# Cross-attention with a quantised feed-forward layer: later loads of the FFN and projection weights, value weights first, and a new order of work on every engine

## The chip, the cores and the metric

The kernel runs on the 8 cores of one Trainium2 chip. Each core computes 512 tokens by itself; the cores exchange nothing. The metric is the device time in microseconds of the slowest core.

## The reference

Inputs are x (2 x 2048 x 512), a context (2 x 128 x 512), a mask over the 128 context positions, four 512 x 512 attention weights, and a 512 x 512 feed-forward (FFN) weight with a bias. All arithmetic is in 32 bits.

```
x = x + xattn(layernorm(x), ctx)          # 16 heads of width 32, 128 keys, masked softmax, then @ W_O
x = x + ffn(layernorm(x))
# ffn: both x and weight go through a block quantisation along the inner axis, blocks of 32:
#   scale = max(max|block| / 7.5, 1e-30); q = nearest value on the FP6 E2M3 grid of block / scale
#   xd = q * scale;  the same for the weight: wd
#   out = xd @ wd.T + bias
```

## The kernel before

A core has 4 token tiles of 128 x 512. The 16 heads lie in 4 chunks of 4 heads. There is one pass: layer norm, query products, row maxima, scores, exponentials, weighing of the values, projection, second layer norm, quantisation, FFN product. Nothing loops: each engine (SyncE, GpSimd, ScalarE, VectorE, TensorE) has a list of calls, written out by hand in the order in which the engine runs them, and semaphores order the engines among themselves. An engine that waits for a semaphore holds up all that stands behind it in its list.

Products whose operands must be exact to 32 bits are made of three products of a high and a low part: (hi, hi), (hi, lo), (lo, hi). ScalarE copies the high part (`xT_high`, `wq_high`, `queries_high`, `wo_high`, `wf_high`, `x_high`; all at L513), and GpSimd or VectorE subtracts it from the source to give the low part (`wq_low` L391, `wo_low` L424 on GpSimd; `queries_low`, `keys_low`, `wf_low`, `x_low`, all L690, on VectorE).

- **SyncE** issues the loads: tokens, context, keys' weights, the queries' weights by chunk of columns (L314), then the FFN weights (L317), the value weights (L320), the projection weights (L323) and the bias, 1 MB for each of the three weights. At the end it issues five stores (L349), each behind the VectorE addition that makes its data.
- **Queries.** `first_queries` and `queries(c, k)` (L1079, L1093) make the queries of the four chunks. The last product of a chunk counts up the semaphore `q_full`. ScalarE copies the result and so frees the bank.
- **Row maxima.** `maxima(c, i)` (L1108) multiplies the queries of chunk c and tile i with block-diagonal keys (`diagonal_keys`, GpSimd L397). There are 16 products; VectorE reduces each one (`row_maxima`, L779) and counts `mx_ready`. The products go through three banks, so a product waits for the reduction of the third one before it. `max_rows` turns 8 of them around and `negate_max` copies them.
- **Scores and sums.** `scores(c)` (L1136, L1139) makes the transposed scores of four heads, less the maxima; `exps(c, 0)` and `exps(c, 1)` (ScalarE, L577) the exponentials. `sum_up(c)` (L1165) adds them up and `weigh(c)` (L1152) multiplies them with the values (`values`, L1122). `sum_up(0)` waits for 15 of the row maxima, since it writes a bank that they use; `weigh(0)` and `max_rows(1)` wait for all 16. `spread_reciprocals` (L1179) and `divide` finish the softmax.
- **FFN weights.** VectorE: `w_amax` (L787), `w_scl` (L791), `w_rscl` (L804), the last of which gives the reciprocal scale of a block row. GpSimd: `w_over` (L406) divides. ScalarE: `round_to_grid` (L554). GpSimd: `w_times` (L411) multiplies back. TensorE: `wf_rows` (L1019) turns a tile around.
- **Projection.** `project(i, k)` (L1203), token tile i and inner chunk k. Behind the last k of a tile stand `residual` and `x1_mean` (VectorE, L867, L872), `centre`, `squares` and `x1_variance` (ScalarE), then `x_amax`, `x_scl`, `x_rscl` (VectorE), `x_rstd` (L381), `x_over`, `x_rescale`, `x_times` (GpSimd), and `xdT_rows` (TensorE, L1019).
- **FFN product.** `feed(n, a, b)` (L1234) for five output parts (three tiles and two halves of the fourth), `output(n)` (VectorE, L889), `add_bias`.

## Time and profile before

| what | value |
|---|---|
| median of the runs | 79.66 us (79.64 to 79.68) |
| the profiled execution, its own time | 79.65 us |
| its span, slowest core (core 1) | 77.9 us |
| spans of the eight cores | 77.0 to 77.9 us |
| TensorE busy | 72.6 us, 93% |
| VectorE, ScalarE, GpSimd busy | 53.9, 42.4, 44.2 us |
| granted TensorE clock | full in all slices of core 1 |
| loads | 6.82 MB read, the DMA engines near full up to about 27 us, then idle until the stores |

The span is the time from the first to the last instruction of a core in the trace; the device time of the same execution has some 1.75 us more around it. The chain of waits is followed back from the last instruction, and its shares say on whose work the end depended. A start time is in microseconds from the span's start. The recorded duration of an instruction includes a part in which the next one already runs: VectorE operations recorded at 0.69 us start some 0.60 us apart.

### The profile page before, as it was taken

The numbers are of one execution on the slowest core, as the hardware profiler recorded it, in microseconds if no ns is written. First come the engines' busy times: TensorE is split into PE (matmuls) and PEld (weight loads), VectorE is DVE, ScalarE is ACT, GpSimd is POOL, SyncE is SP. The second block draws the span as 40 slices with busy tenths as digits, with TensorE's granted clock in tenths as the row PEclk, the third lists the DMA queues.
The fourth block names the chain that finished last, engine by engine and source line by source line (L and its number), as shares of the span: only waits on it lengthen the run. The fifth ranks groups of instructions, "written<-read, shape, count | busy, mean of one in ns | idle before, by whom it ended". The sixth has DMA issues, their size and how long they took to land.

```text
span 77.9 us, 1736 instructions; the slowest of 8 cores (77.0 to 77.9 us)
## 1 busy us (share of the span) xinstructions
PE 72.6 (93%) x659; PEld 52.5 (67%) x659; DVE 53.9 (69%) x126; ACT 42.4 (54%) x72; POOL 44.2 (57%) x67
## 2 busy tenths in 40 slices
PE   2999778999999999999999999999999999999960
PEld 0646659999888775536655645687788868778950
DVE  2296875543899988995755769994588897430960
ACT  3400727484110587648979797261978988552000
POOL 6423109569803994198815174007878997889500
PEclk9999999999999999999999999999999999999999
DMA  1969999899989400000000000000000000300244
GB/s 12 280 137 311 288 339 303 171 345 382 275 283 290 97 0 0 0 0 0 8 0 8 0 0 8 0 0 4 0 4 0 8 0 0 132 2 0 96 165 143
DMA packets 4330, 7.97 MB, mean 102 GB/s; under 512 B 354, under 2 KB 610, under 8 KB 4322
## 3 DMA queue, kind: packets, MB, share of 16 engines
q1 hardware_dynamic: 4320, 7.87, 33.6%
q8 instruction: 5, 0.08, 0.4%
q14 instruction: 3, 0.02, 0.1%
q10 hardware_dynamic: 2, 0.00, 0.0%
HBM read 6.82 MB, written 1.05 MB: 101 GB/s over the span
## 4 chain that ended last, share of the span: by engine, by line
PE 81%; DMA 10%; SPq 3%; ACT 1%; issue 1%; DVE 1%
PE scores L1203 15%; PE scores L1093 11%; DMA wq_raw<-in_L_xattn_W_Q 10%; PE scores L1234 7%; PE bank L1234 7%; PE bank L1108 5%; PE bank L1019 5%; PE scores L1136 5%; PE bank L1152 5%; PE bank L1122 4%; PE bank L1165 4%; PE bank L1079 4%; PE bank L1065 3%; SPq L305 2%; PE scores L1165 1%; PE scores L1139 1%
## 5 line engine op out<-in xcount | busy, mean ns | idle before, releaser
L779 DVE TENSOR_REDUCE row_max<-bank 128x4 f32<-128x512 f32 x16 | 10.6, 686 | 1.3 <-PE bank L1108 1.2
L406 POOL TENSOR_TENSOR ratio<-wf_raw,rscl 128x512 f32<-128x512 f32 x4 | 4.2, 1048 | 12.1 <-DVE rscl L804 12.1
L554 ACT ACTIVATE grid<-ratio 128x512 fp8e4<-128x512 f32 x8 | 5.0, 628 | 6.2 <-POOL ratio L406 6.2
L381 POOL TENSOR_TENSOR rstd<-veps,mhalf 128x1 f32<-128x1 f32 x8 | 4.4, 554 | 5.4 <-DVE veps L754 5.4
L391 POOL TENSOR_TENSOR wq_lo<-wq_raw,wq_hi 128x512 fp32r<-128x512 f32 x4 | 5.2, 1291 | 3.5 <-ACT wq_hi L513 3.5
L1108 PE MATMUL bank<-k_diag,q 128*128 128x512 f32 x16 | 7.0, 466 | 0.0
L1203 PE MATMUL scores<-wo_hi,xnT_hi 128*128 128x512 f32 x16 | 6.6, 411 | 0.0
L1203 PE MATMUL scores<-wo_hi,xnT_lo 128*128 128x512 f32 x16 | 6.4, 398 | 0.0
L1203 PE MATMUL scores<-wo_lo,xnT_hi 128*128 128x512 f32 x16 | 6.3, 395 | 0.0
L424 POOL TENSOR_TENSOR wo_lo<-wo_raw,wo_hi 128x512 fp32r<-128x512 f32 x4 | 5.1, 1280 | 2.1 <-ACT wo_hi L513 2.0
L1024 PE MATMUL bank<-warm_tile 128*128 128x512 bf16 x9 | 4.1, 621 | 1.5 <-DVE warm_tile L693 1.5
L513 ACT ACTIVATE xnT_hi<-scores 128x512 fp32r<-128x512 f32 x4 | 2.4, 591 | 5.8 <-PE scores L1019 5.8
L577 ACT ACTIVATE wq_raw<-scores,mask_bias 128x1024 f32<-128x1024 f32 x4 | 4.2, 1110 | 1.1 <-PE scores L1139 1.1
L411 POOL TENSOR_TENSOR wv_raw<-grid,dscl 128x512 f32<-128x512 fp8e4 x4 | 4.2, 1050 | 1.1 <-ACT grid L554 1.1
L1093 PE MATMUL scores<-xnT_hi,wq_lo 128*128 128x512 f32 x12 | 4.7, 396 | 0.0
L1093 PE MATMUL scores<-xnT_hi,wq_hi 128*128 128x512 f32 x12 | 4.7, 395 | 0.0
L1093 PE MATMUL scores<-xnT_lo,wq_hi 128*128 128x512 f32 x12 | 4.7, 395 | 0.0
L406 POOL TENSOR_TENSOR ratio<-wq_raw,rscl 128x512 f32<-128x512 f32 x4 | 4.2, 1052 | 0.8 <-DVE rscl L816 0.8
L1065 PE MATMUL bank<-ctxT,wk_raw 128*128 128x128 f32 x32 | 4.1, 277 | 0.5 <-DVE mask_bias L710 0.5
L577 ACT ACTIVATE wv_raw<-scores,mask_bias 128x1024 f32<-128x1024 f32 x4 | 4.2, 1111 | 0.5 <-PE scores L1139 0.5
L1234 PE MATMUL bank<-wf_hi,k_diag 128*128 128x512 f32 x16 | 4.4, 407 | 0.0
L1234 PE MATMUL scores<-wf_hi,k_diag 128*128 128x256 f32 (+1 forms) x24 | 4.4, 324 | 0.0
(144 smaller groups left out, 191.3 us busy)
## 6 DMA issues: line engine op xcount, KB each, us to landing
x<-in_x SPq DMA_DIRECT2D x4, 256.0 KB, 4.6
wk_raw<-in_L_xattn_W_K SPq DMA_DIRECT2D x4, 256.0 KB, 8.4
wq_raw<-in_L_xattn_W_Q SPq DMA_DIRECT2D x4, 256.0 KB, 8.4
wf_raw<-in_L_ffn_weight SPq DMA_DIRECT2D x1, 1024.0 KB, 11.9
wv_raw<-in_L_xattn_W_V SPq DMA_DIRECT2D x1, 1024.0 KB, 14.5
wo_raw<-in_L_xattn_W_O SPq DMA_DIRECT2D x1, 1024.0 KB, 17.3
out_x<-x SPq DMA_DIRECT2D x3, 256.0 KB, 2.1
ctx_sb<-in_ctx SPq DMA_DIRECT2D x1, 256.0 KB, 5.2
```

The costliest lines, as they stand in the source:

```text
L381: nc.gpsimd.tensor_tensor(rstd[at], veps[at], mhalf[:], ALU.pow).then_inc(rstd_ready, 1)
L391: nc.gpsimd.tensor_tensor(wq[1][:, c, :], wq_raw[:, c, :], wq[0][:, c, :].bitcast(F32), ALU.subtract).then_inc(wq_lo[c], 1)
L406: nc.gpsimd.tensor_tensor(blocks(ratio[:, m % 2, :]), blocks(src), per_block(rscl[:, m, :]), ALU.mult).then_inc(ratio_ready, 1)
L424: nc.gpsimd.tensor_tensor(wo[1][:, c, :], wo_raw[:, c, :], wo[0][:, c, :].bitcast(F32), ALU.subtract).then_inc(wo_lo[c], 1)
L554: nc.scalar.activation(grid[:, m % 2, :], ratio[:, m % 2, :], ACT.Copy, bias=-TIE, saturate=False).then_inc(grid_ready, 1)
L577: nc.scalar.activation(probs_by_chunk[c % 2][:, 2 * two:2 * two + 2, :], bank_st[two][:], ACT.Exp, bias=mask_bias[:], scale=SCALE).then_in ...
L779: nc.vector.tensor_reduce(row_max[:, i, c // 2, c % 2:P:DH], bank_mx[n % 3].rearrange("p (h k) -> p h k", k=P), AX_X, ALU.max).then_inc(mx ...
L1065: last = nc.tensor.matmul(bank_kT[:, col(c)], wk_raw[:, k, col(c)], ctxT[:, k, :], start=k + c == 0, stop=k == KC - 1, skip_group_check=True)
L1093: last = nc.tensor.matmul(bank_q[c], wq[a][:, c, col(k)], xnT[b][:, k, :], start=k == 0 and n == 0, stop=k == KC - 1 and n == 2)
L1108: nc.tensor.matmul(bank_mx[n % 3], q2[:, 0, c, col(i)], k_diag[:, c, :, :].rearrange("p h k -> p (h k)"), start=True, stop=True).then_inc( ...
L1203: last = nc.tensor.matmul(bank_wo[i], attnT[a][:, k, col(i)], wo[b][:, k, :], start=k == 0 and n == 0, stop=k == KC - 1 and n == 2)
L1234: last = nc.tensor.matmul(ff[:, columns], xdT[a][i % 2][:, k, :], wf[b][:, k, columns], start=(a, b, k) == (0, 0, 0), stop=(a, k) == (1, K ...
```

## The change

The FFN load waits until the four query chunks are done, and the value weights are loaded ahead of it. The orders of all five engines are written anew. On VectorE the block maxima of the FFN weights go from between the row maxima to behind the twelfth; on ScalarE the rounding and the high parts of the projection weights go behind the first exponentials; on GpSimd the FFN and projection work comes behind the four key products. On TensorE the last query products go ahead of maxima products. There are also changes of order later on, in the projection and the second layer norm. No instruction other than the wait is added or removed.

```diff
@@ SyncE
             def load_ffn():
+                sp.wait_ge(q_full, KC)
                 sp.dma_start(wf_raw[:], by_k(w_f)).then_inc(wf_in, 16)
...
             load_queries(3)
+            load_values()
             load_ffn()
-            load_values()
             load_projection()
             load_bias()
@@ GpSimd
             diagonal_keys(0)
+            diagonal_keys(1)
             wq_low(3)
-            diagonal_keys(1)
-            w_over(0)
             diagonal_keys(2)
             diagonal_keys(3)
+            w_over(0)
+            w_over(1)
             w_times(0)
+            wo_low(3)
+            wo_low(0)
             wo_low(1)
-            w_over(1)
-            wo_low(0)
             w_over(2)
-            wo_low(3)
             w_times(1)
-            wo_low(2)
             attn_low(0)
             widen_reciprocals(2)
+            wo_low(2)
             w_over(3)
             w_times(2)
             w_times(3)
+            x_rstd(0)
             x_over(0)
-            x_rstd(0)
+            x_rstd(1)
             x_rescale(0)
+            x_rescale(1)
             x_times(0)
-            x_rstd(1)
             x_over(1)
-            x_rescale(1)
             add_bias(0)
             x_times(1)
@@ ScalarE
             load_table()
+            context_turned()
             xT_high(0)
-            context_turned()
             xT_high(1)
+            pick_rows()
             wq_high(0)
             xT_high(2)
-            clear_maxima()
             wq_high(1)
             xT_high(3)
             wq_high(2)
             keys_high()
+            queries_high(0)
+            clear_maxima()
             wq_high(3)
-            queries_high(0)
             queries_high(1)
-            round_to_grid(0)
             queries_high(2)
-            wo_high(3)
-            pick_rows()
-            wo_high(1)
             queries_high(3)
             negate_max(0)
-            wo_high(0)
             exps(0, 0)
             exps(0, 1)
             values_out()
-            round_to_grid(1)
+            round_to_grid(0)
+            wo_high(3)
             exps(1, 0)
             exps(1, 1)
             negate_max(1)
+            wo_high(0)
+            wo_high(1)
             weighed_values(0)
-            wo_high(2)
             exps(2, 0)
             exps(2, 1)
+            round_to_grid(1)
             wf_high(0)
             weighed_values(1)
             exps(3, 0)
             exps(3, 1)
+            round_to_grid(2)
             weighed_values(2)
-            round_to_grid(2)
             attn_high(1)
+            wf_high(1)
             weighed_values(3)
+            wo_high(2)
...
@@ VectorE
             warm_rows()
             mask_row()
             valid_keys()
+            first_valid()
             x_stats(0)
+            x_moments(0)
             valid_diagonal()
-            first_valid()
-            x_moments(0)
-            pick_matrix()
             x_variance(0)
             x_stats(1)
-            same_heads()
-            x_norm(0)
+            row_picks()
             remainder_rows()
             x_moments(1)
+            mask_column()
             x_variance(1)
+            pick_matrix()
+            x_norm(0)
+            slot_rows()
             x_norm(1)
...
             queries_low(0)
             row_maxima(0, 0)
-            w_amax(0)
-            w_scl(0)
+            keys_low()
             row_maxima(0, 1)
             queries_low(1)
-            w_amax(1)
             row_maxima(0, 2)
-            w_rscl(0)
-            w_scl(1)
             row_maxima(0, 3)
+            negate_rows()
+            queries_low(2)
             row_maxima(1, 0)
             row_maxima(1, 1)
             row_maxima(1, 2)
             row_maxima(1, 3)
-            negate_rows()
-            queries_low(2)
+            queries_low(3)
             row_maxima(2, 0)
-            queries_low(3)
             row_maxima(2, 1)
             row_maxima(2, 2)
-            w_amax(2)
             row_maxima(2, 3)
+            w_amax(0)
+            w_scl(0)
+            w_rscl(0)
+            w_amax(1)
+            row_maxima(3, 0)
+            w_scl(1)
             w_rscl(1)
-            w_scl(2)
-            row_maxima(3, 0)
             row_maxima(3, 1)
-            w_amax(3)
-            w_scl(3)
-            w_rscl(2)
             row_maxima(3, 2)
             row_maxima(3, 3)
+            w_amax(2)
             reciprocals(0)
...
             residual(0)
             x1_mean(0)
+            residual(1)
+            x1_mean(1)
             x_amax(0)
             x_scl(0)
             x_rscl(0)
-            residual(1)
-            x1_mean(1)
-            wf_low(1)
             x_amax(1)
...
             x_rscl(3)
-            output(0)
             x_low(1)
             x_low(2)
+            add_bias(3)
+            x_low(3)
+            output(0)
             output(1)
-            x_low(3)
-            add_bias(3)
             output(2)
@@ TensorE
             keep_warm(6)
+            context()
+            xT(0)
+            xT(1)
             keep_warm(1)
-            xT(0)
-            context()
-            xT(1)
             keys(0)
...
             queries(1, 2)
             maxima(0, 0)
+            maxima(0, 1)
             queries(1, 3)
-            maxima(0, 1)
+            queries(2, 0)
             maxima(0, 2)
-            queries(2, 0)
+            queries(2, 1)
             maxima(0, 3)
-            queries(2, 1)
+            maxima(1, 0)
             queries(2, 2)
-            maxima(1, 0)
+            maxima(1, 1)
+            queries(2, 3)
             queries(3, 0)
             queries(3, 1)
-            maxima(1, 1)
+            queries(3, 2)
+            queries(3, 3)
             maxima(1, 2)
-            queries(2, 3)
             maxima(1, 3)
-            queries(3, 2)
             maxima(2, 0)
+            values(0)
             maxima(2, 1)
-            queries(3, 3)
+            max_rows(0)
             maxima(2, 2)
-            max_rows(0)
+            values(1)
             maxima(2, 3)
-            values(0)
             scores(0)
             maxima(3, 0)
-            values(1)
+            values(2)
             maxima(3, 1)
-            values(2)
             values(3)
             maxima(3, 2)
             scores(1)
...
             spread_reciprocals(1)
+            wf_rows(1)
             sum_up(3)
             weigh(3)
+            project(2, 0)
+            spread_reciprocals(2)
             project(0, 0)
-            spread_reciprocals(2)
-            project(0, 1)
             spread_reciprocals(3)
             project(1, 0)
-            wf_rows(1)
+            project(0, 1)
             project(1, 1)
             project(0, 2)
             project(0, 3)
-            project(2, 0)
             project(1, 2)
...
             wf_rows(2)
             wf_rows(3)
+            project(3, 2)
             xdT_rows(0)
-            project(3, 2)
             project(3, 3)
```

## Rows read from the trace of the kernel before

**Rows 1.** The page's busy time of an engine, its share of the span, its instructions

```profile
PE 72.6 (93%) x659; PEld 52.5 (67%) x659; DVE 53.9 (69%) x126; ACT 42.4 (54%) x72; POOL 44.2 (57%) x67
```

**Rows 2.** Chain of waits in order of time: start us, duration us, what

```profile
3.10 8.01 DMA wq_raw<-in_L_xattn_W_Q
...
11.91 1.19 PE bank L1079 x8
...
28.18 0.69 PE scores L1093 x3
...
29.77 0.86 PE bank L1122 x2
...
75.32 0.42 DVE x L889
```

**Rows 3.** TensorE's waits after its first instruction: us in total, times, longest

```profile
PE bank L1079 <- ACT wq_hi L513: 0.7, 1, 0.7
PE bank L1065 <- DVE mask_bias L710: 0.5, 1, 0.5
```

**Rows 4.** Stretches: busy us by engine, clock, DMA share, GB/s

```profile
17.00:19.70 2.70, 2.70 (x18) 2.39 (x17) 0.98 (x3) 1.44 (x3) 2.70 (x3) 1.00 1.04 386
19.70:23.00 3.30, 3.30 (x16) 2.67 (x15) 2.89 (x6) 0.60 (x1) 1.39 (x2) 1.00 0.97 262
...
76.00:77.00 1.00, 0.00 (x0) 0.00 (x0) 0.00 (x0) 0.00 (x0) 0.00 (x0) 1.00 0.74 259
```

**Rows 5.** Stores by size (median us to landing), and the four token loads of L305

```profile
out_x<-x SPq DMA_DIRECT2D x3, 256.0 KB, 2.1
...
DMA to landing us min/median/max: 2.9/4.6/8.2
```

**Rows 6.** Timeline of TensorE: start us, us, line, tiles, count

```profile
36.72 1.10 PE L1165 MATMUL bank<-wq_raw,slot_ones 128*32 128x64 f32 x64
...
39.34 0.97 PE L1136 MATMUL scores<-q,k 32*128 32x512 f32 x12
```

**Rows 7.** Timeline of VectorE around the row maxima

```profile
24.52 3.22 DVE L779 TENSOR_REDUCE row_max<-bank 128x4 f32<-128x512 f32 x5
...
33.93 0.68 DVE L787 TENSOR_REDUCE amax<-wf_raw 128x16 f32<-128x512 f32 x1
...
35.27 0.69 DVE L779 TENSOR_REDUCE row_max<-bank 128x4 f32<-128x512 f32 x1
36.83 0.69 DVE L779 TENSOR_REDUCE row_max<-bank 128x4 f32<-128x512 f32 x1 [0.87 <-PE bank L1108]
```

**Rows 8.** Timeline of ScalarE around the second exponentials

```profile
35.03 0.60 ACT L513 ACTIVATE v_keys<-bank 128x512 f32<-128x512 f32 x1 [1.10 <-PE bank L1122]
35.53 0.62 ACT L554 ACTIVATE grid<-ratio 128x512 fp8e4<-128x512 f32 x1
36.40 2.12 ACT L577 ACTIVATE wv_raw<-scores,mask_bias 128x1024 f32<-128x1024 f32 x2 [0.25 <-PE scores L1139]
38.45 0.60 ACT L513 ACTIVATE neg_max<-bank 128x512 fp32r<-128x512 f32 x1
```

**Rows 9.** Timelines of VectorE, GpSimd and TensorE in the second layer norm

```profile
54.09 0.69 DVE L867 SCALAR_TENSOR_TENSOR x<-scores,x 128x512 f32<-128x512 f32 x1 [1.01 <-PE scores L1203]
...
55.77 0.69 DVE L787 TENSOR_REDUCE scores<-wq_raw 128x16 f32<-128x512 f32 x1 [0.79 <-ACT wq_raw L598]
...
57.05 1.05 POOL L406 TENSOR_TENSOR ratio<-wq_raw,rscl 128x512 f32<-128x512 f32 x1 [0.82 <-DVE rscl L816]
...
63.09 1.05 POOL L411 TENSOR_TENSOR wv_raw<-grid,dscl 128x512 f32<-128x512 fp8e4 x1
...
60.36 0.60 PE L1019 MATMUL bank<-ident,wv_raw 128*128 128x128 f32 x4
...
64.20 0.66 PE L1019 MATMUL bank<-ident,wv_raw 128*128 128x128 f32 x4
```

**Rows 10.** Store issues on SyncE: all five, and the last four

```profile
66.59 9.54 SPq L349 DMA_DIRECT2D out_x<-x  x5
...
72.70 3.43 SPq L349 DMA_DIRECT2D out_x<-x  x4
```

41 lines of the change are left out of this document (21 added, 20 removed).

## The prediction

> **What bounds the kernel now.** I read the share of the span of each engine first: the reader is to see that TensorE is busy for 72.6 of 77.9 us [rows 1]. The chain of waits comes second [rows 2]. It starts with the DMA of the first query weights, which lands at 11.11 us, passes through one ScalarE copy, and from 11.91 us runs on TensorE to 75.29 us; behind that stand one VectorE addition (0.42 us) and the last store. Third are TensorE's own waits: after the first 12 us the engine shows none, and the two short ones that remain (0.7 and 0.5 us) lie ahead of 12 us [rows 3]. So the time is the arrival of the first query weights, plus 63.4 us of TensorE work, plus a tail of some 2.6 us. A change can win only by an earlier start, a shorter tail or the small gaps between matmuls, and it can lose anywhere that it makes TensorE wait. The profiled execution took 79.65 us against a span of 77.9 us, and the median of the runs is 79.66 us, so 1.75 us are added to every span below.
>
> **The entry: nothing.** The changed kernel issues the same loads up to the last query chunk in the same order, so the query weights land at 11.11 us again, and the copy that waits for them is unmoved. The tiny VectorE operations ahead of that are shuffled (the context's pick matrix now comes behind the second variance), which puts the context's transposes some 0.3 us later and the normalised tokens up to 0.7 us later. Their cover is the idle time ahead of that same copy and the 0.68 us in which TensorE waits for it [rows 3]. Without it this would cost up to 0.7 us. The maxima's clearing moves behind the first query copy; it then ends at 20.4 us, and the first row maximum begins at 20.55 us in the kernel before as well, so I cost it at nothing.
>
> **Where the gate opens.** In the kernel before, the last query product ends at 28.87 us [rows 2], with ten of the sixteen maxima products ahead of it. In the changed order six are ahead, so it ends 4 x 0.23 = 0.93 us earlier, at 27.94 us. Only then does SP issue the FFN load; projection weights and bias are queued behind it on SP, the output stores too, but these begin at 66.59 us [rows 10]. TensorE itself runs the same instructions up to the second score product, only in another order, so it gets there at the same time, if nobody is late.
>
> **The landing of the FFN weights.** The trace of before has no load of 1 MB on an empty queue, so I bound it. The data rate while all cores load was 386 GB/s in the best stretch and 262 GB/s in the next [rows 4], 2.7 to 4.0 us for 1 MB. Around the data, a store of 256 KB took 2.1 us and the first token load 2.9 us [rows 5]; less their own data, 1.1 to 2.2 us. The landing is then 3.8 to 6.2 us behind the issue, 31.7 to 34.1 us; I take the middle, 33.0 us, since both kinds of row describe eight cores that load at once. The projection weights follow by 3.3 us, at 36.3 us (bounds 34.4 and 38.1).
>
> By the Trainium skill, "DMA: Bandwidth & Descriptors", the section with the fixed and the variable part of a transfer, a DMA takes about 2.0 us plus bytes / 436 GB/s; an estimate from that is 4.4 us and a landing at 32.4 us. No row here shows such a load alone. By it the VectorE term below would be nothing and the total lower by 0.15 us.
>
> **VectorE's new wait.** All sixteen row maxima are reduced on VectorE, at 0.60 us each back to back, and block maxima of the FFN weights now stand behind the twelfth. VectorE arrives there at 32.45 us: the second score product's predecessors put the twelfth maximum on TensorE at 31.3 us (27.8 for the start of the next product, three maxima of 0.23, two value products of 0.9, transposes 0.35, two maxima of 0.33), and its reduction ends 1.1 us later. It then waits for the FFN weights until 33.0 us. Queued behind the waiting instruction: the first block's maximum, scale and reciprocal (1.2 us; 1.34 us from start to next start in [rows 7], 1.28 in [rows 9]), the second block's maximum (0.60), row maximum 13 (0.60), scale and reciprocal (0.35), row maxima 14 and 15 (1.20). Maximum 15 is there at 33.0 + 3.95 = 36.95 us, and the sums on TensorE, which wait for it because they use its bank, begin at 37.0 instead of 36.72 us [rows 6]: +0.3 us. With a landing at 31.7 us the start is at 36.4, so nothing; at 34.1 it is 38.1, so +1.4 us.
>
> **ScalarE's new wait.** Ahead of the second pair of exponentials ScalarE now has the values' copy, the rounding of FFN block 0 and the high part of projection chunk 3, each some 0.50 us; before, only the first two stood there and it was idle for the last 0.25 us [rows 8]. The values come at 35.03 us, so the third ends at 36.8 us when the projection weights are there, and the exponentials start at 36.85 instead of 36.40 us. Their 2.05 us and the negation put the second set of maxima at 39.45 us; the third scores, which need it, began at 39.34 us [rows 6] and now begin at 39.65 us through the VectorE term anyway. So this costs nothing more. With the projection weights at 38.1 us the exponentials start at 38.6, 2.2 us late; 0.3 us of that is slack, and +1.9 us are left for this stage.
>
> GpSimd has no work between the fourth key product at 24.3 us and the first reciprocal at 34.2 us, and its subtractions of projection weights then end at 42.5 us, with TensorE's first use at 49 us. That is cover of 6 us; I cost them at nothing. The FFN transposes that move up beside the sums keep their cost of 0.43 us wherever they stand.
>
> **The second layer norm.** One product of token tile 2 moves ahead of tile 0's, 0.70 us, so the first residual begins 0.70 us later than 54.09 us [rows 9]. VectorE then does the second residual ahead of the first block maximum: that moves from 55.77 to 57.0 us, and GpSimd's division from 57.05 to 58.3 us. Behind it GpSimd has the second inverse deviation and two rescales (0.95 us) ahead of the first dequantised block, which is out at 61.3 us. TensorE wants it at 60.36 + 0.70 = 61.05 us, since one more projection product stands ahead. That is 0.3 us late. The next block goes through the bias addition on GpSimd again and is out at 64.6 instead of 64.15 us, and TensorE turned it at 64.20 us [rows 9]: +0.45 us. The third block gives 0.1 us back, as the squares' inverse deviation is off its path. I take +0.4 us, with bounds of 0 and +0.7.
>
> **The tail.** The first output addition moved from 65.9 us to behind the last remainder, about 72.8 us. Now four VectorE additions and 1 MB of stores fall in the last 4 us, where 0.75 MB did [rows 10]. The additions fit: 3 x 0.60 + 0.42 us end at 75.0 us, ahead of TensorE. The stores flowed at 259 GB/s in the last busy slice [rows 4], where 256 KB more are 1.0 us; between the first and the last of them SP has 2.0 us, so most of it is hidden. I take +0.2 us, bounds 0 and +1.0.
>
> **Sum:** 0.3 + 0 + 0.4 + 0.2 = +0.9 us, 79.65 + 0.9 = 80.5 us.
>
> **The rivals.** (1) *Slower by over 2%: the weights come late.* The place is VectorE's wait ahead of row maximum 13, and ScalarE's wait ahead of the second exponentials. The limit of 2% (1.6 us here, about what a measurement of this kernel can tell from no change) is passed when this stage costs 1.0 us, i.e. from an FFN landing at 33.7 us or a projection landing at 37.2 us. For it: the slowest core sets the time, and the stretch at 262 GB/s shows that the rate falls when all load. Against it: the 386 GB/s stretch. At a late but not extreme 34.0 us the sum is 1.3 + 0.4 + 0.2 = 1.9 us, 81.6 us. (2) *Nothing shows.* The landing is at 32.4 us or earlier and the two later terms are absorbed by slack that my chain of single durations misses: 79.6 us. It is also what a landing by the page's rule would favour. (3) *Slightly faster.* VectorE and ScalarE are freed of weight work between 21 and 30 us, the maxima go through sooner, and GpSimd stops being late for the second and third dequantised blocks (0.1 us each): 79.3 us. Against it: TensorE shows no wait in the stretch where they are freed, so there is nothing to win.
>
> **Numbers.** The forecast has a chance of 0.48, rival 1 0.24, rival 2 0.20 and rival 3 0.08. The range goes from 79.4, between rivals 2 and 3, to 81.9, past rival 1's price and short of the sum of the latest landings (1.9 + 0.4 + 0.2 = 2.5, 82.2 us). Faster by over 2% would need 78.1 us, which only an earlier query load could give: 0.02. Slower by over 2% is rival 1 with a little of the forecast's upper end, less a little of its own lower end: 0.23. Within 2%: 0.75.
>
> **What would show it.** In the profile after: FFN weights that land about 5 us behind an issue at 28 us; a VectorE wait of about 0.5 us for them ahead of a block maximum at 33 us; exponentials of the second chunk at 36.85 us; the sums at 37.0 us; the first dequantised tokens turned at 61.6 us; stores packed behind 73 us. The prediction is wrong if the gate opens elsewhere than at 28 us, if the landing is past 34 us, or if TensorE finds a wait in the first 28 us, where I count none.

## The result and the profile after

The changed kernel takes 85.35 us (median of 11 runs, 84.57 to 86.58) against 79.77 us for the kernel before on the same chip. The ratio is 1.072, with a 95% interval of 1.068 to 1.076: 5.6 us slower, where the prediction had +0.9 us and ended its range at 81.9 us. The profiled execution took 85.34 us with a span of 83.6 us on its slowest core, so again about 1.75 us lie around the span; the span grew by 5.7 us. Some executions, whatever the kernel, show a lower granted clock and a longer time on part of the cores, as all seven of the kernel before did on the chip of the first four experiments (87.16 us, two or four cores near a clock of 0.85); the ratios leave such executions out.

The spans and granted clocks of the cores come first. The reader is to see that the cores now differ by 4.4 us, where they differed by 0.9 us, and that the two shortest are the two whose clock never fell. Span and mean granted TensorE clock:

```profile
core 0: 82.4 us, clock 0.979
core 1: 83.2 us, clock 0.979
core 2: 83.6 us, clock 0.980
core 3: 79.2 us, clock 1.000
core 4: 81.8 us, clock 0.979
core 5: 81.9 us, clock 0.979
core 6: 83.6 us, clock 0.980
core 7: 80.7 us, clock 1.000
```

The chain of waits on core 2, the slowest, over the stretch that matters (start us, duration us, what):

```profile
26.77 2.12 PE scores L1094 x9
28.88 0.02 issue
28.90 7.77 DMA wf_raw<-in_L_ffn_weight
...
36.70 0.70 DVE amax L788
...
37.42 0.19 DVE scl L792
...
37.62 0.25 DVE rscl L805
37.88 0.55 DVE amax L788
38.42 0.59 DVE row_max L780
39.02 0.09 DVE scl L792
...
39.13 0.25 DVE rscl L805
39.38 1.15 DVE row_max L780 x2
...
40.67 1.93 PE bank L1166 x64
```

In [rows 2] nothing but TensorE stood on the chain from 11.91 us, behind one ScalarE copy, to the last output addition. Now the chain leaves TensorE with the last query product at 28.88 us and waits 7.77 us for the FFN weights. It then runs through VectorE's block maxima and the row maxima queued behind them, and returns to TensorE at 40.67 us, with the sums that began at 36.72 us in [rows 6].

TensorE over the same stretch, from the timeline of core 2 (start us, duration us, line, tiles, count, and in brackets the idle time before and who ended it):

```profile
36.93 0.40 PE L1140 MATMUL scores<-neg_max,pick_max 32*128 32x512 f32 x4
39.07 0.51 PE L1109 MATMUL bank<-k_diag,q 128*128 128x512 f32 x1 [1.74 <-DVE row_max L780]
40.67 1.93 PE L1166 MATMUL bank<-wq_raw,slot_ones 128*32 128x64 f32 x64 [1.09 <-DVE row_max L780]
...
44.57 0.97 PE L1137 MATMUL scores<-q,k 32*128 32x512 f32 x12
```

TensorE has nothing in front of it that it may run: the last maxima product needs a bank that row maximum 13 frees, and the sums need a bank that row maximum 15 frees. It idles for 1.74 and 1.09 us. Then the sums take 1.93 us where the same 64 matmuls took 1.10 us in [rows 6].

The stretches show why. Columns: stretch, its length, busy us (and instructions) of TensorE, its weight loads, VectorE, ScalarE and GpSimd, granted clock, DMA share, GB/s.

```profile
29.00:31.00 2.00, 2.00 (x11) 1.21 (x10) 1.86 (x4) 0.50 (x1) 0.00 (x0) 1.00 0.11 7
31.00:33.00 2.00, 2.00 (x18) 1.08 (x20) 2.00 (x5) 0.60 (x1) 0.00 (x0) 1.00 0.73 170
33.00:35.00 2.00, 2.00 (x17) 1.08 (x10) 0.42 (x1) 1.34 (x2) 0.00 (x0) 1.00 0.94 238
35.00:37.00 2.00, 2.00 (x20) 1.02 (x18) 0.30 (x1) 1.38 (x2) 0.00 (x0) 1.00 1.03 369
37.00:39.00 2.00, 0.33 (x8) 0.00 (x0) 1.93 (x6) 0.00 (x0) 1.04 (x1) 1.00 1.00 375
39.00:41.00 2.00, 0.84 (x16) 0.55 (x19) 1.97 (x6) 1.96 (x3) 1.54 (x3) 0.80 0.06 22
41.00:43.00 2.00, 2.00 (x62) 1.83 (x55) 1.05 (x3) 1.19 (x2) 1.75 (x2) 0.50 0.04 8
43.00:45.00 2.00, 2.00 (x20) 0.79 (x22) 1.63 (x6) 1.32 (x3) 0.12 (x1) 0.85 0.00 0
45.00:47.00 2.00, 2.00 (x84) 1.36 (x80) 0.13 (x1) 1.98 (x4) 2.00 (x2) 1.00 0.00 0
```

TensorE was busy for 0.33 and 0.84 of two times 2 us. During the second idle time, at about 40.2 us, the granted clock fell to 0.50, that is 1.2 instead of 2.4 GHz, and it stayed there until about 43.6 us. Core 3, which idled for less than 1 us there, kept the full clock and has a span of 79.2 us; its weights had also landed first. The rates show where the weights were late as well. The load was issued at 28.90 us, and up to 31 us the DMA engines moved 7 GB/s; then they moved 170 and 238 GB/s, under the 262 GB/s that [rows 4] had as the low end.

**The account of the slowest core.** Core 2 after against core 1 before, start of the same work on TensorE:

| work | before | after | later by |
|---|---|---|---|
| sums of chunk 0 | 36.72 | 40.67 | 3.95 |
| third scores | 39.34 | 44.57 | 5.23 |
| last addition of outputs, VectorE | 75.32 | 80.84 | 5.52 |
| end of the span | 77.9 | 83.6 | 5.7 |

So 3.95 us arise ahead of the sums, 1.28 us between the sums and the third scores, at half clock, 0.29 us in the whole rest of the projection, second layer norm and FFN product, and 0.2 us in the tail. Of the first 3.95 us, 0.96 are the gate (issue at 28.90 instead of the 27.94 us foreseen), 2.7 the landing (7.77 instead of 5.06 us behind the issue), and 0.3 were foreseen. This split is core 2's own. Core 1 opened its gate at 27.93 us, as foreseen, and still ended at 83.2 us, since its weights took 8.2 us; the late gate alone does not make the slowest core.

**The entry** made up the 0.96 us. On core 2 the delay begins long before the gate. First two lines of core 1 before, then core 2 after (TensorE, VectorE, GpSimd):

```profile
7.45 1.06 PE L1050 MATMUL bank<-pick,ctx_sb 128*128 128x128 f32 x8
13.68 0.55 DVE L759 TENSOR_SCALAR xn<-x,mv,rstd 128x512 f32<-128x512 f32 x1 [0.75 <-POOL rstd L381]
...
7.21 2.05 PE L1051 MATMUL bank<-pick,ctx_sb 128*128 128x128 f32 x8 [0.43 <-DMA ctx_sb<-in_ctx]
...
15.64 0.55 PE L1020 MATMUL scores<-ident,xn 128*128 128x128 f32 x3 [0.52 <-DVE xn L760]
...
13.95 1.63 DVE L760 TENSOR_SCALAR xn<-x,mv,rstd 128x512 f32<-128x512 f32 x1
...
14.03 1.27 POOL L392 TENSOR_TENSOR wq_lo<-wq_raw,wq_hi 128x512 fp32r<-128x512 f32 x1
```

The eight transposes of the context took 1.06 us on core 1 before and take 2.05 us here; but cores 2 and 6 of the kernel before also took 1.9 us for them. The normalisation of the fourth tile took 0.55 us before and takes 1.63 us here: GpSimd began its subtraction 0.08 us behind it and VectorE ended only 0.28 us behind GpSimd's end. TensorE then waits 0.52 us for that tile. On the other seven cores of this execution the subtraction began 0.2 us or more later than the normalisation, which took 0.55 us; core 6 is among them, and its span is 83.6 us too.

### The profile page after: what moved, and what is told of

Read it like the earlier page. It is cut to its first block, busy times and chain, and to the rows that moved or that the text cites. A ratio compares the mean times of both kernels' runs of the same rounds, so it can differ in the third digit from the quotient of the medians.

```text
span 83.6 us, 1736 instructions; the slowest of 8 cores (79.2 to 83.6 us)
## 1 busy us (share of the span) xinstructions
PE 75.4 (90%) x659; PEld 54.5 (65%) x659; DVE 53.1 (64%) x126; ACT 42.2 (50%) x72; POOL 45.3 (54%) x67
## 3 DMA queue, kind: packets, MB, share of 16 engines
HBM read 6.82 MB, written 1.05 MB: 94 GB/s over the span
## 4 chain that ended last, share of the span: by engine, by line
PE 68%; DMA 16%; DVE 6%; POOL 2%; issue 2%; ACT 2%; SPq 1%; POOLq 0%
PE scores L1204 14%; PE scores L1094 10%; DMA wf_raw<-in_L_ffn_weight 9%; DMA ctx_sb<-in_ctx 6%; PE bank L1235 6%; PE bank L1153 5%; PE bank L1020 5%; PE scores L1235 5%; PE bank L1166 4%; PE bank L1080 3%; PE bank L1066 3%; PE bank L1051 2%; PE scores L1020 2%; PE scores L1137 2%; DVE row_max L780 2%; POOL wv_raw L412 2%
## 5 line engine op out<-in xcount | busy, mean ns | idle before, releaser
L1109 PE MATMUL bank<-k_diag,q 128*128 128x512 f32 x16 | 7.6, 513 | 1.8 <-DVE row_max L780 1.8
L691 DVE TENSOR_TENSOR k_diag<-bank,k_diag 128x512 fp32r<-128x512 f32 x4 | 2.8, 689 | 4.9 <-ACT k_diag L514 4.9
L1109 PEld LDWEIGHTS bank<-k_diag,q 128*128 128x128 f32 x16 | 3.0, 188 | 4.0 <-DVE row_max L780 2.8
L412 POOL TENSOR_TENSOR wv_raw<-grid,dscl 128x512 f32<-128x512 fp8e4 x4 | 4.7, 1171 | 0.6 <-ACT grid L555 0.6
L788 DVE TENSOR_REDUCE amax<-wf_raw 128x16 f32<-128x512 f32 x4 | 2.7, 665 | 3.3 <-DMA wf_raw<-in_L_ffn_weight 3.3
L691 DVE TENSOR_TENSOR xnT_lo<-scores,xnT_hi 128x512 fp32r<-128x512 f32 x4 | 2.7, 687 | 3.2 <-ACT xnT_hi L514 3.2
L514 ACT ACTIVATE q<-scores 128x512 fp32r<-128x512 f32 x3 | 1.8, 598 | 5.8 <-PE scores L1094 5.8
L514 ACT ACTIVATE k_diag<-bank 128x512 fp32r<-128x512 f32 x4 | 2.4, 598 | 4.4 <-PE bank L1020 4.3
```

Source lines behind the costliest of these rows:

```text
L412: nc.gpsimd.tensor_tensor(blocks(dequantised(m)), blocks(grid[:, m % 2, :]), per_block(scl[:, m, :] if m < TILES else dscl[:, m - TILES, : ...
L691: nc.vector.tensor_tensor(dst, src, hi_part.bitcast(F32), ALU.subtract).then_inc(ready, 1)
L1109: nc.tensor.matmul(bank_mx[n % 3], q2[:, 0, c, col(i)], k_diag[:, c, :, :].rearrange("p h k -> p (h k)"), start=True, stop=True).then_inc( ...
```

## The experiments

**What they are to tell apart.** My theory from the two traces is additive: late weights hold VectorE, which holds TensorE; TensorE's idle time costs a second time as half clock; and the new entry costs something by itself. Against it stand three others: that the order of the late work is at fault and not the weights' arrival; that two loads issued together slow each other, so that one of them could simply wait; and that the orders behind the entry (second layer norm, tail) carry a good part.

The kernel before took 87.16 us on the chip of the first four runs, against 79.8 to 81.4 us on the others. So those four are compared with each other only, and the questions of e1, e3 and e4 were taken up again elsewhere. In all experiments "the entry" is everything up to the first row maximum at about 17 us.

### Without the gate; with one load at a time

```diff
 # e1_no_gate
             def load_ffn():
-                sp.wait_ge(q_full, KC)
 # e2_wo_later: the changed kernel, and
             def load_projection():
+                sp.wait_ge(wf_in, 16)
                 sp.dma_start(wo_raw[:], ...)
```

> The changed kernel without the wait for the query products: the three 1 MB loads are issued one behind the other at about 8 us, value weights first, and every order is that of the changed kernel. Theory A (the loss is the FFN weights that land at 33 to 37 us, VectorE's wait for them and what follows): VectorE waits for no weights, TensorE has no idle stretch between 37 and 41 us, its clock stays full, and the time is 80.0 to 80.8 us, the rest being the later third transposes of the entry and the second layer norm. Theory B (the new orders cost it, whatever the loads do): 83 us or more.

Measured: 81.86 us, with spans of 77.6 to 80.5 us. No VectorE wait for weights is left, nor any idle of TensorE behind it. Removing one wait, with all new orders kept, gives back most of the loss: 81.86 us against 88.07, 84.21 and 87.65 us of the three kernels with the gate on this chip. The time is above the 80.0 to 80.8 us expected. On the four cores with the longest spans (0, 2, 5 and 6) the normalisation of the fourth tile took 1.48 to 1.59 us. This pointed to a second, smaller loss in the entry.

> The changed kernel with one more wait: the projection load is issued only when the FFN weights have landed. It asks why the FFN weights took 5.1 to 8.2 us from issue to landing. Theory A (they share the DMA engines with the projection weights issued 0.4 us behind them): the FFN weights land within 5.5 us of their issue on all cores, the projection weights some 5 us behind that, and the time falls to 82.5 to 84 us. Theory B (a load of 1 MB by eight cores at once takes that long by itself): the FFN weights still take 7 us or more on the slowest core, the projection weights come later than before, and the time is 85 to 87 us.

Measured: 88.07 us, above the ranges of both theories. Alone in the queue the FFN load lands 5.0 to 6.5 us behind its issue, instead of 5.1 to 8.2 us. So the projection load behind it does take part of its rate; the latest landing is 1.7 us earlier without it. But the projection weights now come 10.3 to 12.9 us behind the gate, and TensorE waits 1.7 to 3.2 us for the second set of negated maxima, since ScalarE stands at the high part of a projection chunk ahead of the second exponentials. That is the prediction's ScalarE wait; in the changed kernel itself it was covered.

### Filling the idle time; the row maxima first

```diff
 # e3_fill: 12 matmuls of the warm tile into an unused bank
+            fill(8)
             maxima(3, 3)
+            fill(4)
             sum_up(0)
 # e4_maxima_first, VectorE
+            row_maxima(3, 0)
+            row_maxima(3, 1)
+            row_maxima(3, 2)
+            row_maxima(3, 3)
             w_amax(0)
             w_scl(0)
             w_rscl(0)
             w_amax(1)
-            row_maxima(3, 0)
             w_scl(1)
             w_rscl(1)
-            row_maxima(3, 1)
-            row_maxima(3, 2)
-            row_maxima(3, 3)
```

> The changed kernel with twelve more matmuls on a tile of ones into a bank that is free, eight ahead of the last maxima product and four ahead of the first sums, where TensorE stands idle. Each takes 0.21 us at the full clock, so the eight fill 1.7 us and the four 0.9 us of idle time. Theory A (the idle stretch brings the half clock, and 3.5 us at half clock cost 1.75 us): the granted clock stays at 1.00 on the cores that had 0.98, and the time is 83.4 to 84.2 us. Theory B (the clock is not what costs, since VectorE and ScalarE bound this stretch): 85.0 to 85.6 us, whatever the clock does.

Measured: 84.21 us; the mean granted clock is 0.99 or 1.00 on every core, and it is 1.00 in all stretches from 37 to 45 us on the slowest. VectorE still waits 2.2 us there for the weights. So the idle time is what brings the clock down. What that is worth in time is measured with e12, on one chip.

> The changed kernel with VectorE's work on the first two FFN blocks behind the last row maximum, not ahead of row maximum 13. Theory A (VectorE's wait in front of the maxima is the whole loss): sums at 37.7 us on the slowest core, no half clock, 81 to 82 us. Theory B (ScalarE's wait for the rounded FFN block and for the projection weights, ahead of the second exponentials, holds the third scores at 42.8 us or later by itself): the sums are early, TensorE then idles ahead of the third scores, and the time is 83 to 85 us.

Measured: 87.65 us, 3.4 us above e3 and above the ranges of both theories, although no row maximum waits for a weight any more. The waits of TensorE and of ScalarE on its slowest core (engine, line, who released it, us in total, times, longest):

```profile
PE scores L1137 <- ACT neg_max L514: 4.2, 1, 4.2
...
ACT grid L555 <- POOL ratio L407: 4.1, 1, 4.1
```

The wait moved by one engine and grew. ScalarE stands at `round_to_grid(0)`, which needs GpSimd's quotient, which needs VectorE's reciprocal, which now comes behind four reductions. The second exponentials are queued behind it.

### Copies of both; maxima and exponentials first; the entry alone

```diff
 # e5_maxima_exps_first: e4, and on ScalarE
             values_out()
-            round_to_grid(0)
-            wo_high(3)
             exps(1, 0)
             exps(1, 1)
             negate_max(1)
-            wo_high(0)
-            wo_high(1)
+            round_to_grid(0)
             weighed_values(0)
+            wo_high(3)
...
 # wo_high(0) behind exps(2, 1), wo_high(1) behind exps(3, 1)
 # e6_entry: e1, with the orders of the kernel before up to the first row maximum, e.g.
-            keep_warm(6)
-            context()
-            xT(0)
-            xT(1)
-            keep_warm(1)
+            keep_warm(6)
+            keep_warm(1)
+            xT(0)
+            context()
+            xT(1)
```

> The kernel before, unchanged, profiled beside the others. In the comparison of the first four experiments it took 87.2 us, where it took 79.7 us beside the changed kernel. Theory A: on that chip something of its first 12 us went otherwise (a later load, and with it TensorE's first rise to the full clock), and a profile shows half-rate matmuls past 12 us and a time of 86 to 88 us. Theory B: it was an exception of that call, and the kernel takes 79.5 to 80.1 us again with a profile like that of before.

> The changed kernel, unchanged, on the same chip as the other kernels of this call. Theory A (its loss is in its own waits, and it is the same on each chip): 84.6 to 86.6 us, with a half clock between 38 and 44 us on most cores. Theory B (the loss against the kernel before depends on the chip): it differs by over 1.5 us from 85.35 us.

Measured: 80.02 us for the copy of the kernel before (ratio 0.998, 0.995 to 1.001), and 87.06 us for the copy of the changed one (five runs: 85.02, 85.03, 87.06, 87.19 and 87.99 us). The three slower ones lie outside the 84.6 to 86.6 us expected, so on this chip the changed kernel itself varies by 3 us. The copy of before shows context transposes of 1.06 to 1.92 us, depending on the core, and yet spans of 77.0 to 78.4 us.

> The changed kernel with VectorE's work on the FFN weights behind the last row maximum, and ScalarE's rounding of FFN block 0 and high parts of the projection weights behind the second exponentials and their maxima. The loads stay where the change put them. Theory A (it is the two places of work on late weights, ahead of row maximum 13 and ahead of the second exponentials, that turn the late loads into waits of TensorE): no idle stretch of TensorE over 0.5 us between 35 and 45 us, clock full, and 80.3 to 81.8 us. Theory B (the late weights are needed in time by the transposes of FFN block 0 and by the projection, wherever the work stands): waits appear there, and the time is 83 us or more.

Measured: 89.84 us, ratio 1.121 (1.113 to 1.129), the slowest of all. Between 37 and 43 us TensorE now idles for 0.4 us in all. Later on it waits 3.1 us instead, for the second FFN tile that it turns around. GpSimd's timeline shows why:

```profile
50.81 1.26 POOL L425 TENSOR_TENSOR wo_lo<-wo_raw,wo_hi 128x512 fp32r<-128x512 f32 x1 [3.33 <-ACT wo_hi L514]
...
53.04 1.04 POOL L412 TENSOR_TENSOR wf_raw<-grid,scl 128x512 f32<-128x512 fp8e4 x1
```

It idles for 3.33 us in front of a projection chunk whose high part I had moved behind the last exponentials, and the FFN tile is queued behind that. VectorE's small operations are longer as well:

```profile
43.24 1.02 DVE L792 TENSOR_SCALAR scl<-amax 128x16 f32<-128x16 f32 x1
44.18 1.38 DVE L840 SCALAR_TENSOR_TENSOR rec_rows<-rec_hi,neg_low,ctx_sb 128x64 f32<-128x64 f32 x1
```

In the changed kernel these take 0.17 and 0.28 us. Here GpSimd has an operation of 1.05 us from 43.18 us and one of 1.28 us from 44.19 us, and each of VectorE's two ends within 0.1 us of the end of GpSimd's.

> The changed kernel without the wait for the query products (as in the first experiment), and with the first 17 us of TensorE, ScalarE and VectorE in the order of the kernel before. Theory A (the context's transposes moved ahead of the tokens' make TensorE wait for the context load right behind the warming matmuls, its first rise to the full clock then comes 2 to 4 us later on most cores, and the first queries are later): the context's and tokens' transposes run at full rate, the slow cores of that experiment (79.2 to 80.5 us) come down to 78 us, and the time is 79.5 to 80.2 us. Theory B (the entry is hidden under the arrival of the query weights and costs nothing): the same time as that experiment, 81 to 82 us.

Measured: 80.43 us, ratio 1.0035 (0.999 to 1.008). Without the gate, and with the entry of before, the changed kernel is as fast as the kernel before. All the other new orders, from the interleaving of query and maxima products to the second layer norm and the last additions, cost 0.3 us together, with an interval of -0.1 to +0.7 us. The time is just above the 79.5 to 80.2 us expected. The normalisation takes 0.55 us, since GpSimd starts its subtraction later:

```profile
13.59 0.55 DVE L759 TENSOR_SCALAR xn<-x,mv,rstd 128x512 f32<-128x512 f32 x1 [0.66 <-POOL rstd L381]
...
14.43 1.28 POOL L391 TENSOR_TENSOR wq_lo<-wq_raw,wq_hi 128x512 fp32r<-128x512 f32 x1 [0.87 <-ACT wq_hi L513]
```

### The gate with the entry of before, and what else is in the entry

```diff
 # e7_entry_gate: e6, and the changed kernel's wait again
+                sp.wait_ge(q_full, KC)
 # e8_all_first: e7, with every block maximum behind the row maxima, round_to_grid(0) and the
 # high parts of the projection weights behind the second exponentials, their low parts
 # 1 and 3 later on GpSimd, and the work on FFN tile 1 (wf_high, wf_low, wf_rows) later
 # e9_warm_longer: e1, and
-            keep_warm(6)
+            keep_warm(9)
             context()
             xT(0)
             xT(1)
-            keep_warm(1)
 # e10_apart: e1, and for wq_low(1) on GpSimd
+                if c == 1:
+                    pool.wait_ge(xn_ready, TILES)
```

> The changed kernel with its wait and its orders from the first query product on, but the first 17 us in the order of the kernel before. It measures the wait and the work on late weights without the entry. Theory A (the two losses add up: the entry 1.4 us, the late weights the rest of 5.6 us): 83.5 to 84.5 us, with the half clock behind the idle stretch at 38 us on most cores. Theory B (a late entry is what makes the late weights collide, since it is the slowest core's): below 82.5 us.

Measured: 85.21 and 85.57 us, above the 83.5 to 84.5 us expected, and two executions of 178.4 and 243.0 us. No profile exists of those two and I have no explanation for them; the run was repeated (e7b below), and all five executions there lie between 85.3 and 86.3 us.

> As the run before it in this call (wait kept, entry of the kernel before), with VectorE's work on the FFN weights behind the last row maximum, ScalarE's rounding and high parts behind the second exponentials, the low part of projection chunk 3 last, and the transposes of FFN block 1 back behind the second token tile's first product. Theory A (the wait itself is free, the two places of work on late weights are the loss): TensorE has no idle stretch over 0.5 us between 35 and 60 us, and the time is 80.2 to 81.5 us. Theory B (ScalarE has no room for the four high parts and four roundings among its exponentials once the idle time ahead of them is gone): TensorE waits for exponentials or for the projection's parts, 82 us or more.

Measured: 89.66 us, with five executions from 87.55 to 90.42 us. The profiled one is the fastest, and it is still 2.0 us above the 85.57 us of e7. VectorE waits for no weights any more. A wait of TensorE, two stretches with columns as above, and VectorE and GpSimd just before that wait ends, at 55.8 us:

```profile
PE scores L1180 <- DVE rec_wide L849: 2.9, 1, 2.9
...
40.00:44.00 4.00, 3.10 (x88) 1.61 (x80) 3.93 (x8) 4.00 (x7) 3.30 (x3) 1.00 0.02 4
44.00:48.00 4.00, 3.53 (x89) 1.93 (x89) 3.97 (x10) 2.75 (x4) 2.05 (x2) 1.00 0.00 0
...
52.71 1.35 DVE L840 SCALAR_TENSOR_TENSOR rec_rows<-rec_hi,neg_low,ctx_sb 128x64 f32<-128x64 f32 x1
54.10 1.65 DVE L849 TENSOR_TENSOR rec_wide<-rec_rows,slot_mask 128x512 fp32r<-128x512 f32 x1
...
51.46 3.75 POOL L425 TENSOR_TENSOR wo_lo<-wo_raw,wo_hi 128x512 fp32r<-128x512 f32 x3
```

VectorE is busy for 7.9 of these 8 us, where in the kernel before its work on the FFN weights lay between 21 and 35 us. But part of that busy time is no work. While GpSimd does three projection parts one behind the other, from 51.46 to 55.21 us, a scale takes 1.32 instead of 0.17 us and the next two operations 1.35 and 1.65 instead of 0.28 and 0.69 us. Those two end the 2.9 us for which TensorE waits. Seven of the eight cores show that wait at 2.9 us; on core 5 the scale took 0.16 us, and the wait is 1.7 us. So VectorE is the bound here both because the late work is packed and because GpSimd's packed work holds it up.

> The changed kernel without the wait for the query products, and with nine warming matmuls ahead of the context's transposes in place of six ahead and one behind the tokens' transposes (two more in all), so that TensorE does not stand idle while the context lands. Theory A (the entry's loss is the late first rise to the full clock, brought by the idle stretch of 0.3 to 0.7 us): the context's transposes take 1.1 us on every core, not 2.05, and the time is 80.0 to 81.0 us, as with the entry of the kernel before. Theory B (the loss is the order of the transposes and of VectorE's work itself): no gain on the same kernel with six, 81.5 us or more.

> The changed kernel without the wait for the query products, and with GpSimd's low part of query chunk 1 held until the fourth token tile is normalised. In four cores of the first experiment these two began within 0.1 us of each other, and VectorE's normalisation took 1.5 us where it takes 0.54 us alone. Theory A (VectorE's instruction is held up by GpSimd's): it takes 0.54 us on all cores, and the slow cores gain up to 0.9 us, 81.0 to 81.5 us. Theory B (it is the load or something else that slows it): it still takes 1.5 us on some cores, and the time is the same or longer.

Measured: 82.34 and 82.48 us, where the kernel before took 81.34 us. In e9 the context's transposes still take 1.05 to 1.92 us, so the extra warm matmuls did not even them out, and what they cost is not tested. The normalisation took 1.48 us on the five cores where GpSimd's subtraction began within 0.1 us of it, and 0.55 us on the other three. In e10 it takes 0.55 us on all eight, so what lengthens it is GpSimd's subtraction. But e10, which also holds that subtraction back, is 1.4% above the kernel before, and e9 1.2%. So the lengthened normalisation is real and is not by itself the cost of the entry.

### The size of each part, on one chip

```diff
 # e1b_no_gate = e1, e7b_entry_gate = e7, repeated
 # e11_gate_two: e7, with
-                sp.wait_ge(q_full, KC)
+                sp.wait_ge(q_full, 2)
 # e12_entry_gate_fill: e7, with the 12 fill matmuls of e3
```

> The kernel of the first experiment again (the changed kernel without the wait), beside the three that follow. Theory A (without the wait what is left of the loss is the entry): a ratio to the kernel before of 1.015 to 1.03. Theory B (the orders cost nothing, and the first call's chip was the cause): 1.00 to 1.01.

> The changed kernel's wait and orders with the entry of the kernel before, again. Theory A (late weights and half clock are the larger part, 3.5 to 5 us): a ratio of 1.045 to 1.06. Theory B (without the late entry the weights are early enough): below 1.03.

> As e7b_entry_gate, but the FFN load waits for two query chunks, not four, so that it is issued at 21 to 22 us. Theory A (only a landing behind VectorE's need at 32 us costs): the FFN weights land by 30 us, VectorE does not wait for them, and the ratio is 0.995 to 1.01. Theory B (a load cut off from the others is slow by itself, and later projection weights hold ScalarE up in any case): 1.02 or more.

> As e7b_entry_gate, with the twelve matmuls in TensorE's idle stretch of the third experiment. Theory A (half clock for some 3.5 us): 1.0 to 1.8 us less than e7b_entry_gate, and no half clock between 38 and 44 us. Theory B (no gain; what follows the idle stretch is bound by ScalarE): within 0.5 us of it.

Measured, the kernel before being 81.37 us:

| kernel | entry | gate | us | ratio (95%) |
|---|---|---|---|---|
| e1b | new | none | 82.73 | 1.015 (1.004 to 1.026) |
| e11 | before | after 2 chunks | 82.60 | 1.015 (1.003 to 1.026) |
| e12 | before | after 4, filled | 84.47 | 1.038 (1.030 to 1.046) |
| e7b | before | after 4 | 85.73 | 1.055 (1.045 to 1.064) |

With e6 at 1.0035 and the changed kernel at 1.072, the parts add up, within what these intervals allow (about one point on each difference). The gate is worth 5.1% (e7b against e6, on different chips) to 5.7% (the changed kernel against e1b), the entry 1.1 to 1.7%, everything else 0.3%. Of the gate, 1.7% is half clock (e7b against e12, 1.26 us); the five executions of e7b all lie above those of e12. The entry's 1.1% is inside the overlap of the intervals of e1b and e6 and rests on more than that pair: e9 and e10, with the new entry, are 1.2 and 1.4% above the kernel before on their own chip.

The stretches of core 7 show the last point, e7b first:

```profile
37.00:39.00 2.00, 0.49 (x1) 0.19 (x1) 1.97 (x6) 1.24 (x3) 1.54 (x2) 0.92 0.36 66
39.00:41.00 2.00, 1.61 (x62) 1.64 (x64) 1.43 (x3) 1.92 (x2) 2.00 (x3) 0.50 0.04 8
41.00:43.00 2.00, 2.00 (x21) 1.00 (x16) 1.52 (x6) 0.59 (x2) 0.47 (x1) 0.50 0.00 0
43.00:45.00 2.00, 2.00 (x16) 0.74 (x12) 0.62 (x2) 1.64 (x4) 1.40 (x2) 0.50 0.00 0
```

and e12:

```profile
37.00:39.00 2.00, 2.00 (x10) 0.89 (x9) 1.97 (x6) 0.70 (x2) 1.33 (x2) 1.00 0.89 326
39.00:41.00 2.00, 1.92 (x69) 1.21 (x67) 1.97 (x4) 2.00 (x3) 2.00 (x3) 1.00 0.00 0
```

With the fill TensorE is busy and its clock stays at 1.00, though the weights come no earlier. Without it the clock is at 0.50 for three stretches. In e7b cores 1, 5, 6 and 7 fell to half clock, the four that idled for 1.6 to 1.7 us and again for about 1.0; on the others no idle time was longer than 1.1 us, and they kept it.

e11 opens the gate after two chunks, at 20.8 to 22.3 us, and the FFN weights land 5.1 to 7.5 us later, by 29.3 us at the latest. No core shows a VectorE wait for them. That takes away 3.1 us of the gate's cost. The ratio lies between the ranges of the two theories. Whether the last 1.1% against e6 are the gate or the chip is open, as e6 did not run in this set.

Two things were not tried. One is the FFN wait with VectorE's order of before: its first block maximum stands ahead of the query work that opens the gate, so the two would wait for each other. The other is a version that beats the kernel before: no run pointed to one.

## Why the prediction was wrong, step by step

- **"The entry: nothing."** This step failed, and it is a small one. It priced only the shift of the tiny VectorE operations and covered it with an idle time. It did not look at what GpSimd does at the moment a VectorE operation is shifted to: the normalisation of 0.55 us became one of 1.63 us on core 2. Without the gate the new entry costs some 1.1% (1.015 against 1.0035, on different chips; 1.2 and 1.4% in e9 and e10). "TensorE finds a wait in the first 28 us, where I count none" was named as a sign of being wrong, and it is there: 0.52 us at 15.64 us. Which part of the entry costs how much stays open, since e10 removed one suspect and gained nothing, and e9 did not remove its own.
- **The gate at 27.94 us.** Right by its own working on the core that [rows 2] come from: 27.93 us on core 1. The range over the cores is 27.14 to 28.90 us, and the slowest core, 2, was the late one, through the entry.
- **The landing 5.0 us behind the issue, bounds 3.8 to 6.2.** This step failed by size, and it is the largest term. Measured 5.1, 6.5, 7.1, 7.4, 7.5, 7.8, 7.8 and 8.2 us; only core 3 is within the bounds. The estimate from the Trainium skill, "DMA: Bandwidth & Descriptors", was 4.4 us. The Trainium skill fits that formula to transfers of one core issued through GpSimd, while these come from SyncE on eight cores; measured against it, the trace disagrees on all eight. The part around the data held on core 2: 7 GB/s for the first 2.1 us, where I had 1.1 to 2.2 us. The part for the data was mis-sized: 5.7 us, where I had 2.7 to 4.0. In that time the slices add up to some 1.4 MB (an estimate: 0.34, 0.48 and 0.62 MB), so about 0.4 MB of it belong to the projection load. That load is issued 0.42 us behind the FFN load and takes part of its rate (FFN load alone: 5.0 to 6.5 us, e2), which my bounds left out. The rest is a rate of 170 and 238 GB/s in the slices from 31 to 35 us, below each of the rates that I used. That eight cores open their gates within 1.8 us of one another may be the reason; no run had fewer cores loading, so it is not shown.
- **VectorE's wait and what is queued behind it.** The mechanism was right, line by line, and so was its length from the landing to the sums: I worked out 4.0 us (33.0 to 37.0), and it took 3.97 (36.70 to 40.67). On each of the eight cores the sums begin 3.97 or 3.98 us behind the first block maximum. The 0.3 us became 3.95 us only because the landing was 3.7 us later than forecast.
- **ScalarE's wait costs nothing more.** Right on the slowest core: the exponentials began at 40.09 instead of 36.85 us, but the third scores followed directly on TensorE's own work at 44.57 us. In part this is luck: the projection weights landed at 39.3 us, past the bound of 38.1 us, and cost nothing only because ScalarE, held by VectorE's late reciprocal, came to them at 39.57 us. On cores 3 and 7, where the FFN weights landed first, TensorE does wait 0.7 and 0.3 us for the second negated maxima. e2 and e4 show how little was missing: 1.7 to 4.2 us as soon as one thing in front of it moves.
- **The price of an idle TensorE.** Not a term of the sum at all. Both my forecast and rival 1 counted an idle microsecond as a microsecond. It brought 1.28 us on the slowest core, 1.26 us by experiment. The Trainium skill, "TensorE: Matmul & The Clock Gate", says that the throttled state is the default and activity is what releases it; the trace agrees, with 0.50 granted from about 40.2 us, behind 1.74 us of idle time and inside a second one, and 1.00 in e12, where the gaps were filled.
- **The second layer norm, +0.4, and the tail, +0.2.** From the third scores to the last addition 0.29 us were added, and 0.2 us behind that (the spans are rounded to 0.1). e6 gives 0.3 us for these and all other orders together (-0.1 to +0.7). So the two terms are about 0.3 us together, somewhat less than forecast. Of these, one wait of 0.5 us stands in the trace, ahead of the turning of the fourth tile, where GpSimd's last multiplication took 1.54 instead of 1.04 us.
- **Rival 1** named the place, the engine and the direction, and was priced at 81.6 us from a landing at 34.0 us; with the measured 36.7 us its own arithmetic gives 4.0 + 0.4 + 0.2, or 84.3 us. The remaining 1.1 us is half clock (1.28 us), less 0.05 us in the first term and 0.1 us in the two later ones on this core. It deserved more than 0.24. The bounds of the landing were worked out from a store and from an average rate of cores that were all in full flow; neither row shows two 1 MB loads that start from rest on eight cores at once.

## What to carry to other kernels

A load that is made to wait for compute needs a consumer that is late enough for the slowest core's landing, here 8.2 us for 1 MB, and not for the median's; where two loads open together, count both. Before a wait is put on a queue that runs in order, list everything behind it up to the engine that sets the time: here one block maximum held four row maxima, they held two banks, and those held TensorE. An idle stretch of a few microseconds on TensorE is to be priced again as half clock on the work that follows, which the 12 dummy matmuls of e12 took away again (1.26 us). Moving the late work somewhere else brought another wait each time: ScalarE's for GpSimd's quotient (e4), GpSimd's for a high part moved too far back (e5), VectorE's operations held up by GpSimd (e8). And where a small VectorE operation is suddenly long, look at what GpSimd does in the same microsecond.

## What the runs showed of the hardware

- **TensorE's clock** fell to 0.50 behind an idle time of 1.74 us, one matmul, and most of a second idle time of 1.09 us, and the half clock lasted about 3.4 us on core 2 (0.8, 2.0 and 0.6 us of three stretches) and over 6 us on core 7 of e7b. It also fell on core 0 of the changed kernel, behind two idle times of 1.1 us, and stayed up on core 3 of e7b, with 0.9 and 1.1 us, and on core 6 of e7, with 1.2 and 1.1 us. So the length of the idle times does not tell alone, in these runs, whether it falls.
- **VectorE is held by GpSimd.** A normalisation of 0.55 us took 1.48 to 1.63 us when a GpSimd subtraction began within 0.1 us of it, and 0.55 us on all eight cores once the two were kept apart (e10). Where it was held in the changed kernel, in e1 and in e9 it ended 0.27 to 0.29 us behind GpSimd's end. Scales and small products of 0.17 and 0.28 us took 1.02 and 1.38 us (e5). The Trainium skill, "SBUF — State Buffer", "Who interferes with whom", says of the port pair that the two engines share that whoever issues first gets it for the whole instruction, and that the other is fully blocked and not just slowed. The size agrees: 0.85 to 1.1 us are added, close to one GpSimd operation (1.05 to 1.28 us). The order agrees in eight of ten cases: in e9 and on three cores of e1 GpSimd's subtraction is recorded as begun 0.04 to 0.07 us ahead. On core 2 of the changed kernel and of e1 the normalisation is recorded as begun 0.08 and 0.03 us ahead and is still the one that was held, so there the record does not show who was first.
- **The same eight transposes at 7 to 8 us** took 1.06 us on some cores and 1.9 to 2.05 us on others, in the kernel before too, while the granted clock read 1.00. At that time the record of the clock does not explain the durations.
- **Two executions of e7** took 178 and 243 us, with five normal ones of the same kernel on another chip. Unexplained.
